# GpSimd computes the third bfloat16 part of the weighted features in four graph attention layers

## The edit

The loop over the third parts moves from VectorE's program to GpSimd's, with the same two waits. VectorE's loop then runs a product and the rest of the turn before, eleven times. The number of `whole` buffers gets a name and stays 3. The formulas, operands and types of the instructions are the same.

```diff
-        whole = s.sb("whole", [P, 3, 5, H, DW], F32)
+        whole = s.sb("whole", [P, WHOLES, 5, H, DW], F32)
...
         @block.gpsimd
         def _(pool):
             pool.memset(ones[:], 1.0).then_inc(ones_set, 1)
+            for n in range(10):
+                pool.wait_ge(mid_done, n + 1)
+                pool.wait_ge(rest_done, n + 1)
+                pool.tensor_tensor(part(n, 2), whole[:, n % WHOLES], part(n, 1), ALU.subtract).then_inc(lo_done, 1)
...
-                if n >= 3:
-                    dve.wait_ge(lo_done, n - 2)
+                if n >= WHOLES:
+                    dve.wait_ge(lo_done, n - WHOLES + 1)
...
-            def low(n):
-                dve.wait_ge(mid_done, n + 1)
-                dve.wait_ge(rest_done, n + 1)
-                dve.tensor_tensor(part(n, 2), whole[:, n % 3], part(n, 1), ALU.subtract).then_inc(lo_done, 1)
-
-            for n in range(12):
+            for n in range(11):
                 if n < 10:
                     column(n)
-                if 1 <= n <= 10:
+                if n >= 1:
                     rest_of(n - 1)
-                if n >= 2:
-                    low(n - 2)
...
+WHOLES = 3
```

More of the change, by code:

```diff
@@ L1547, in _ @@
                     act.wait_ge(column_set, n + 1)
-                    act.copy(part(n, 0), whole[:, n % 3]).then_inc(hi_done, 1)
+                    act.copy(part(n, 0), whole[:, n % WHOLES]).then_inc(hi_done, 1)
                 if n >= 1:
                     act.wait_ge(rest_done, n)
-                    act.copy(part(n - 1, 1), whole[:, (n - 1) % 3]).then_inc(mid_done, 1)
+                    act.copy(part(n - 1, 1), whole[:, (n - 1) % WHOLES]).then_inc(mid_done, 1)
             act.wait_ge(exps, 4)
@@ L1605, in column @@
                 dve.wait_ge(exps, side + 1)
-                if n >= 3:
-                    dve.wait_ge(lo_done, n - 2)
-                dve.tensor_tensor(whole[:, n % 3, :, :, 0:D].rearrange("p b h d -> p (b h) d"),
+                if n >= WHOLES:
+                    dve.wait_ge(lo_done, n - WHOLES + 1)
+                dve.tensor_tensor(whole[:, n % WHOLES, :, :, 0:D].rearrange("p b h d -> p (b h) d"),
                                   ps_o[:, g % 2, 0:5 * 256].rearrange("p (n d) -> p n d", d=D),
                                   spread(weight[:, 5 * g:5 * g + 5, :].rearrange("p b h -> p (b h)"), 5 * H, D), ALU.mult).then_inc(scaled, 1)
-                dve.tensor_copy(whole[:, n % 3, :, :, D], weight[:, 5 * g:5 * g + 5, :]).then_inc(column_set, 1)
+                dve.tensor_copy(whole[:, n % WHOLES, :, :, D], weight[:, 5 * g:5 * g + 5, :]).then_inc(column_set, 1)
             def rest_of(n):
@@ L1616, in rest_of @@
                 dve.wait_ge(column_set, n + 1)
-                dve.tensor_tensor(whole[:, n % 3], whole[:, n % 3], part(n, 0), ALU.subtract).then_inc(rest_done, 1)
-            def low(n):
-                dve.wait_ge(mid_done, n + 1)
-                dve.wait_ge(rest_done, n + 1)
-                dve.tensor_tensor(part(n, 2), whole[:, n % 3], part(n, 1), ALU.subtract).then_inc(lo_done, 1)
-            for n in range(12):
+                dve.tensor_tensor(whole[:, n % WHOLES], whole[:, n % WHOLES], part(n, 0), ALU.subtract).then_inc(rest_done, 1)
+            for n in range(11):
                 if n < 10:
                     column(n)
-                if 1 <= n <= 10:
+                if n >= 1:
                     rest_of(n - 1)
-                if n >= 2:
-                    low(n - 2)
             dve.wait_ge(lo_done, 10)
```

## The program it belongs to

```python
feat = (h @ W).reshape(N, H, D)
el = jnp.sum(feat * al[None], axis=-1)
er = jnp.sum(feat * ar[None], axis=-1)
e = jax.nn.leaky_relu(el[src] + er[dst], NEG_SLOPE)
m = jax.ops.segment_max(e, dst, num_segments=N)
ex = jnp.exp(e - m[dst])
den = jax.ops.segment_sum(ex, dst, num_segments=N)
msg = (ex / den[dst])[:, :, None] * feat[src]
out = jax.ops.segment_sum(msg, dst, num_segments=N)
```

## Baseline

| | |
|---|---|
| time, median of 3 runs | 4063.41 us (4061.39 to 4065.71) |
| time of the profiled execution | 4062.65 us |
| its span in the profile | 4060.5 us |
| busy: PE, DVE, ACT, POOL | 2871.3, 3355.4, 2714.2, 1328.7 us |
| ten turns of the first layer, first product to last third part | 1930.0 to 1975.0 us |
| in 1930 to 1975 us busy: PE, DVE, ACT, POOL | 19.41, 44.01, 27.39, 0.00 us |
| a product, a rest, a third part (DVE) | 1492, 1506, 1506 ns (medians, first layer) |
| a first and a second cast (ACT) | 1294, 1297 ns (medians, first layer) |

### Its profile

How to read it: one execution, slowest core, us unless ns; L and a number is a source line. 1 busy time by engine, 2 the same in 40 slices (tenths; PEclk the granted TensorE clock), 3 DMA queues, 4 the chain that set the end, 5 groups by cost and what they waited for, 6 DMA issues and landing times. The chain is left out here.

```text
span 4060.5 us, 76166 instructions
## 1 busy us (share of the span) xinstructions
PE 2871.3 (71%) x28039; PEld 2437.5 (60%) x28039; DVE 3355.4 (83%) x5926; ACT 2714.2 (67%) x5607; POOL 1328.7 (33%) x1111
## 2 busy tenths in 40 slices
PE   1215454446981566664699996999969999769997
PEld 0113232324651343432699985999949999569997
DVE  4997777746643788877999998999979999799998
ACT  1226666652122554552799986999959999689997
POOL 1777888877776777760000000000000000000000
PEclk9997666668995666776899998999989999889999
DMA  8222222226831222231021210121111212102122
GB/s 303 33 28 29 38 29 36 19 9 163 200 92 48 54 54 53 54 43 40 8 80 49 64 54 25 49 82 50 52 41 49 67 53 64 45 14 77 49 64 65
DMA packets 328345, 246.45 MB, mean 61 GB/s; under 512 B 83504, under 2 KB 316210, under 8 KB 326962
## 3 DMA queue, kind: packets, MB, share of 16 engines
q1 hardware_dynamic: 244476, 188.23, 15.8%
q0 software_dynamic: 78944, 29.73, 7.6%
q10 hardware_dynamic: 4566, 23.91, 1.5%
HBM read 213.46 MB, written 28.32 MB: 60 GB/s over the span
## 5 line engine op out<-in xcount | busy, mean ns | idle before, releaser
L450 POOL DMA_INDIRECT table<-adj_value,adj_cell x392 | 622.7, 1588 | 226.3 <-issue 146.0
L750 DVE TENSOR_SCALAR_CACHE_REDUCE adj_same<-adj_rows,adj_key 128x1792 bf16<-128x1792 f32 (+1 forms) x392 | 457.8, 1209 | 145.1 <-PE adj_ps_c L523 81.7
L523 PE MATMUL adj_ps_c<-adj_pair,adj_same 128*128 128x2 bf16 x2940 | 130.5, 165 | 492.3 <-DVE adj_same L750 179.4
L1163 POOL DMA_INDIRECT l_row<-node_rows,l_rec x416 | 420.0, 1010 | 134.2 <-issue 126.5
L1708 PE MATMUL g3a_ps<-g_parts,g3a_pos 128*128 128x195 bf16 x2500 | 429.2, 248 | 40.0 <-DVE g3a_side L1814 38.8
L1708 PE MATMUL g0a_ps<-g_parts,g0a_pos 128*128 128x195 bf16 x2500 | 428.5, 248 | 37.9 <-DVE g0a_side L1814 36.4
L1708 PE MATMUL g1a_ps<-g_parts,g1a_pos 128*128 128x195 bf16 x2500 | 429.0, 248 | 34.6 <-DVE g1a_side L1814 33.2
L1708 PE MATMUL g2a_ps<-g_parts,g2a_pos 128*128 128x195 bf16 x2500 | 428.3, 248 | 35.4 <-DVE g2a_side L1814 33.9
L523 PEld LDWEIGHTS adj_ps_c<-adj_pair,adj_same 128*128 128x128 bf16 x2940 | 125.3, 103 | 545.9 <-issue 520.2
L1176 PE MATMUL l_ps<-l_value,l_hot 128*128 128x260 f32 x832 | 333.4, 560 | 156.4 <-DVE l_acc L1344 90.3
L1710 PE MATMUL g3a_ps<-g_parts,g3a_side 128*128 128x195 bf16 x2500 | 429.0, 248 | 0.0
(11 more groups left out here) (431 smaller groups left out, 7141.7 us busy)
## 6 DMA issues: line engine op xcount, KB each, us to landing
gcn_cols<-table SPq DMA_DIRECT2D x24, 1600.0 KB
g_cols<-table SPq DMA_DIRECT2D x32, 1024.0 KB, 5.4
adj_rows<-key_rows SPq DMA_DIRECT2D x28, 896.0 KB, 4.5
table<-zeros ACTq DMA_DIRECT2D x8, 2512.5 KB, 27.0
g_cols<-table SPq DMA_DIRECT2D x16, 1152.0 KB, 5.9
g_cols<-table SPq DMA_DIRECT2D x24, 768.0 KB, 4.7
g_er<-er_rows SPq DMA_DIRECT2D x64, 256.0 KB, 3.5
g_cols<-table SPq DMA_DIRECT2D x12, 864.0 KB, 5.1
```

The source lines that it names most:

```text
L450: pool.indirect_dma_start(out=table.rearrange("(w o) -> w o", o=1), out_offset=bass.IndirectOffsetOnAxis(cell[:, u, k:k + 1], 0), in_=valu ...
L523: last = pe.matmul(ps[u][:, 2 * k:2 * k + 2], same[:, r * GT + k, :], equal, start=(j == 0 and k == 0), stop=False, skip_group_check=True)
L750: dve.tensor_scalar(same[:, r * GT + j:(r + 1) * GT, :].rearrange("p k q -> p (k q)"), rows[:, u, j * P:GT * P], key[:, bass.ds(n * GT + j ...
L1163: pool.indirect_dma_start(out=row[:, u, k, :], out_offset=None, in_=node_rows, in_offset=bass.IndirectOffsetOnAxis(rec[:, j, 0:1].bitcast( ...
```

## On the chip

The kernel needs nearly the same time, 0.29% more.

The changed kernel takes 4074.34 us (median of 7 runs, 4072.21 to 4077.55) against 4062.49 us before (median of 7 as well); the ratio is 1.0029, with a 95% interval of 1.0017 to 1.0041. It is 11.9 us slower.

What follows compares the result with a forecast made beforehand. It took VectorE's rest and GpSimd's third part, excluding each other, to bound turns at about 5.6 us. Over 40 turns 24 to 44 us, plus 5 us for last third parts: about 38 us more, 4101 us (4030 to 4125).

Steps and rivals of the forecast that it cites:

- VectorE bounds the turns, and 1.5 us a turn go from it.: In the 40 turns, VectorE is the bound at 4.54 us each; losing the third part saves up to 60 us.
- GpSimd's subtraction takes about 2.8 us, by bounds of 1.9 and 3.7 us from other instructions.: Third part on GpSimd: 1.9 us with one input, 3.7 us if the second costs as much; 2.8 us estimated.
- It excludes VectorE's rest, because both read two operands from SBUF.: In each turn, GpSimd's third part and VectorE's 1.5 us rest cannot run together, as both want two operands.
- So a turn is a cast, a third part and a rest in a row, 5.6 us, 1.1 us more than before, or 0.6 us more where VectorE now and then gets ahead; 38 us in all.: Each turn: 1.3 + 2.8 + 1.5 us; 24 to 44 us over 40 turns, about 38 us more expected in all.
- the assumed order: In each turn, GpSimd's third part goes before VectorE's next rest, making a turn about 5.6 us.
- The last third part adds 1.3 us a layer.: At each layer's end, the last third part, on GpSimd, adds 1.3 us, 5 us in all.
- Without exclusion three buffers still suffice, with 8.6 us from a product to its third part, and the time is 4018 us.: Turns, if both run side by side: VectorE's 3.0 us bounds, 4018 us; faster by over 0.2% had chance 0.24.
- The forecast's gain of 45 us: Whole kernel, if rest and third part run side by side: time falls by about 45 us to 4018 us.
- its 5 us at the ends: At the layers' ends, the last third parts on GpSimd add 5 us in all, 1.3 us a layer.

## Afterwards

### Why the prediction had the direction and not the size

The change cost 11.9 us where about 38 us were forecast. The main cause of the slowdown: GpSimd's subtraction, which makes the third part (2.56 us), and VectorE's subtraction of the first part, the rest (1.50 us), can't run side by side. In the first layer two turns now take 9.29 us where they took 9.09 us, and all ten 48.2 us where they took 45.0 us, although VectorE's own work in them fell from 44.0 to 33.0 us. When the rest and the small copy after the product read PSUM in place of one SBUF operand, with everything else of the changed kernel as it was, the kernel took 4040.7 us in place of 4074.3 us; the same edit in the kernel before changed nothing (4061.9 against 4061.6 us). In both, ones stood in PSUM, so these two kernels leave out the true values.

- *VectorE bounds the turns, and 1.5 us a turn go from it.* Right, 4.54 us a turn before. After the change the work left to VectorE is 3.0 us a turn.
- *GpSimd's subtraction takes about 2.8 us, by bounds of 1.9 and 3.7 us from other instructions.* It took 2.56 us.
- *It excludes VectorE's rest, because both read two operands from SBUF.* Right as to the exclusion: where both start together, GpSimd's subtraction takes 3.92 us, 1.36 us more. The reason is not the whole of it, as the small copy, with one SBUF operand, was held too. The Trainium skill (SBUF — State Buffer, "Who interferes with whom") states that a VectorE instruction with two SBUF inputs contends with a GpSimd one that reads SBUF, and one with at most one SBUF input does not unless it is in a two-port mode; the trace agrees, with 3.92 us against 2.57 us once an operand came from PSUM.
- *So a turn is a cast, a third part and a rest in a row, 5.6 us, 1.1 us more than before, or 0.6 us more where VectorE now and then gets ahead; 38 us in all.* This is the step that failed: it took for granted that the third part goes ahead of the next rest. ScalarE's second cast and VectorE's next product and copy end within 0.1 us of each other, so the next rest and the third part come up together (both 1943.76 us into the span), and in every second turn of the steady stretch VectorE went first, by at most 0.02 us in the rows. From that rest to the next one, two third parts follow each other, the second beside a product: 6.39 us. With 2.90 us to the rest after it, a pair of turns costs 9.29 us, only 0.1 us a turn more than before. With a wait that made GpSimd always go first, a turn took 5.61 us, as forecast, and the kernel 4120.2 us. So the price of a turn in the assumed order was right, and that order did not occur in the steady turns.
- *The last third part adds 1.3 us a layer.* It was too little: the ends of the stage, not its middle, hold most of the loss. From the last product on, the first layer went from 8.70 to 10.31 us, since two third parts of 2.5 us each follow each other there and the copy ahead of them is held; from the first product to the fourth, the first that waits for a buffer, it went from 8.96 to 9.98 us, which stood in no term. The six turns between rose from 27.28 to 27.86 us. Together 1.6 + 1.0 + 0.6 = 3.2 us a layer, 12.8 us in four, against 11.9 us measured.
- *Without exclusion three buffers still suffice, with 8.6 us from a product to its third part, and the time is 4018 us.* They don't suffice. With the exclusion lifted, a buffer was in use for 9.9 to 11.2 us from the start of its product to the end of its third part, and for 8.5 us only in the first turn, which has no rest of an earlier turn ahead of it on VectorE; two turns took 7.11 us, with 1.21 us of waiting for a buffer, and the kernel 4040.7 us. The forecast's gain of 45 us isn't worked out either: 1.5 us off each of 40 turns, less its 5 us at the ends, would be some 55 us.

That the direction came out right was in part luck. With the exclusion the middle turns are only 0.1 us each above before, and one more buffer turns the loss into a small gain. With a fourth buffer and the exclusion as it is, GpSimd works without a gap and the kernel takes 4053.6 us, 0.16% below the kernel before (0.06 to 0.26%). So the three buffers add to the loss, but they aren't its main cause: a turn is still 3.87 us, not VectorE's 3.0 us.

### What to carry to other kernels

Before work moves from VectorE to GpSimd, look at the operands of what stays on VectorE: here an operation with two SBUF operands, and even a small float32 copy out of SBUF, took its turn with GpSimd's subtraction, while one fed from PSUM ran beside it. Where two engines exclude each other, the order in which they come up sets the price: work out which one is ready first, to a tenth of a microsecond, and price both orders. Look for such a wait in the longest durations of a group, not in the idle times.

### What was not expected of the hardware

A copy of 20 float32 elements out of SBUF, 177 ns alone, was held by GpSimd's subtraction for up to 1.02 us, and up to 1.16 us with four buffers, though it reads one SBUF operand; from PSUM it took 184 ns beside that subtraction. Whether the copy ran in the two-port mode that the rule above excepts, no run here shows. The product just ahead of it, 1280 elements with one operand in PSUM, was not held (1.49 us).

The held instruction shows the wait as duration: a third part of 3.92 us in the changed kernel, and a rest of 3.77 us with four buffers. The profile counts that as busy, so GpSimd's 30.81 us in the stage holds about 5 us of waiting (ten times 2.56 us is 25.6 us).
